# An attention kernel in which GpSimd splits the negated maxima into two bf16 terms, and a norm's shift is four small operations

## The diff under test

The two operations that make nmb move from VectorE to GpSimd, with a semaphore of their own (nmb_ok); VectorE keeps the negated reduction to nm. GpSimd's stream gets the splits of blocks 0, 1 and 2 between its rotations and those of blocks 3 to 7 behind the addition of the output bias. For the norms of the third kind, the shift nb of a group is no longer one operation on two SBUF tensors but four operations on one element per partition each, with the scale as a per-partition scalar operand; the norms of the first kind are left as they were.

```diff
@@ -268,7 +268,7 @@
     swap_ok, cos_ok, sin_ok, rot_ok, hi_ok, rest_ok, mid_ok, low_ok = (
         sem(n) for n in ("swap_ok", "cos_ok", "sin_ok", "rot_ok", "hi_ok", "rest_ok", "mid_ok", "low_ok"))
     part_out = [sem(f"part_out{p}") for p in range(3)]
-    mx_ok, mx_done, nm_ok, m_in = (sem(n) for n in ("mx_ok", "mx_done", "nm_ok", "m_in"))
+    mx_ok, mx_done, nm_ok, nmb_ok, m_in = (sem(n) for n in ("mx_ok", "mx_done", "nm_ok", "nmb_ok", "m_in"))
     sc_ok, p_ok, pv_ok, o_done, rec_ok = (sem(n) for n in ("sc_ok", "p_ok", "pv_ok", "o_done", "rec_ok"))
     own_bias, c_tr, c_sb, wo_ok, x3_ok, ff_ok, y_ok, stored = (
         sem(n) for n in ("own_bias", "c_tr", "c_sb", "wo_ok", "x3_ok", "ff_ok", "y_ok", "stored"))
@@ -406,6 +406,12 @@
                 pool.wait_ge(part_out[2], g * OUT[2])
             pool.tensor_tensor(hml[:, 2, :, :], kc[g % 2], hml[:, 1, :, :], ALU.subtract).then_inc(low_ok, 1)
 
+        def split_maxima(n):
+            pool.wait_ge(nm_ok, n + 1)
+            pool.tensor_copy(nmb[:, n, 0, :], nm[:, n, :]).then_inc(nmb_ok, 1)
+            pool.wait_ge(nmb_ok, 2 * n + 1)
+            pool.tensor_tensor(nmb[:, n, 1, :], nm[:, n, :], nmb[:, n, 0, :], ALU.subtract).then_inc(nmb_ok, 1)
+
         cosines(0)
         cosines(1)
         low(0)
@@ -413,17 +419,22 @@
         cosines(2)
         sines(2)
         rotated(2)
+        split_maxima(0)
         cosines(3)
         rest(2)
         sines(3)
         low(2)
         rotated(3)
+        split_maxima(1)
         rest(3)
+        split_maxima(2)
         low(3)
 
 
         pool.wait_ge(own_in, 16 * (GT + 1))
         pool.tensor_tensor(xo, xo, wo_bias.unsqueeze(1).to_broadcast([P, GROUPS, D]), ALU.add).then_inc(own_bias, 1)
+        for n in range(3, len(BLOCKS)):
+            split_maxima(n)
 
 
     @block.scalar
@@ -632,7 +643,12 @@
             e = LN[ln, g]
             scale_of(e)
             dve.wait_ge(rs_ok, SCALE[ln, g] + 1)
-            dve.scalar_tensor_tensor(nb[:, e, :], mv[:, e, :, 0], -1.0, rs[:, e, :], ALU.mult, ALU.mult).then_inc(nb_ok, 1)
+            if ln == 1:
+                dve.scalar_tensor_tensor(nb[:, e, :], mv[:, e, :, 0], -1.0, rs[:, e, :], ALU.mult, ALU.mult).then_inc(nb_ok, 1)
+            else:
+                for j in range(GT):
+                    last = dve.tensor_scalar(nb[:, e, j:j + 1], mv[:, e, j, 0:1], rs[:, e, j:j + 1], -1.0, ALU.mult, ALU.mult)
+                last.then_inc(nb_ok, 1)
 
         def add_attention(g, halves=range(2)):
 
@@ -739,10 +755,6 @@
 
             dve.wait_ge(mx_done, BLOCK_MAXIMA[n])
             dve.tensor_reduce(nm[:, n, :], pm[:, n, :, :], AX.X, ALU.max, negate=True).then_inc(nm_ok, 1)
-            dve.wait_ge(nm_ok, 3 * n + 1)
-            dve.tensor_copy(nmb[:, n, 0, :], nm[:, n, :]).then_inc(nm_ok, 1)
-            dve.wait_ge(nm_ok, 3 * n + 2)
-            dve.tensor_tensor(nmb[:, n, 1, :], nm[:, n, :], nmb[:, n, 0, :], ALU.subtract).then_inc(nm_ok, 1)
 
         for g in range(GROUPS):
             first_statistics(g)
@@ -946,7 +958,7 @@
                                      kst[0:KROWS, u * HG + h, c * GTOK:c * GTOK + keys], start=True, stop=True)
             elif item[0] == "rows":
                 n = item[1]
-                pe.wait_ge(nm_ok, 3 * n + 3)
+                pe.wait_ge(nmb_ok, 2 * n + 2)
                 last = pe.transpose(ps[0:2 * JA, bank, 0:P // 2].bitcast(BF16), nmb[:, n, :, :].rearrange("p o n -> p (o n)"),
                                     ident_b[:, :])
             elif item[0] == "back":
```

## The computation

```python
def _layernorm(x, axis=-1, eps=1e-05):
    m = jnp.mean(x, axis=axis, keepdims=True)
    v = jnp.var(x, axis=axis, keepdims=True)
    return (x - m) / jnp.sqrt(v + eps)

# softmax attention (16 heads of 16), rope(q), rope(k) before it
scores = jnp.einsum('bnqh,bnkh->bnqk', q, k) / scale
scores = jnp.where(causal, scores, jnp.finfo(scores.dtype).min)
attn = jax.nn.softmax(scores, axis=-1)
ctx = jnp.einsum('bnqk,bnkh->bnqh', attn, v)

x = x + _L0_attn_a_ref(_layernorm(x))      # linear attention
x = x + _L0_ffn_ref(_layernorm(x))
x = x + _L0_attn_b_ref(_layernorm(x))      # softmax attention
x = x + _L0_ffn_ref(_layernorm(x))
```

## The kernel as it stood

| | before |
|---|---|
| time, median of 3 (lowest to highest) | 277.24 us (276.88 to 277.36) |
| the profiled execution: time, span of its slowest core | 278.92 us, 276.8 us |
| spans of the 8 cores | 272.3 to 276.8 us |
| busy, share of the span: PE, DVE, ACT, POOL | 87%, 64%, 48%, 17% |
| chain that ended last: PE, DVE, DMA, ACT, POOL | 56%, 22%, 7%, 7%, 0% |
| of it: DVE, the second bf16 term (line 745) | 2% |

### One profiled run, no edit

The page is one execution under the profiler, slowest core; times in us unless marked ns, Lnnn a source line. Parts: engine busy times, 40 slices in busy tenths (PEclk is TensorE's granted clock), DMA queues, the critical chain, the costliest instruction groups (busy, mean ns, idle before and its releaser), DMA issues.

```text
span 276.8 us, 6744 instructions; the slowest of 8 cores (272.3 to 276.8 us)
## 1 busy us (share of the span) xinstructions
PE 241.8 (87%) x2673; PEld 165.3 (60%) x2673; DVE 178.5 (64%) x465; ACT 133.0 (48%) x218; POOL 47.6 (17%) x37
## 2 busy tenths in 40 slices
PE   0997999999999988698596989899999999899964
PEld 0895478788767664444243556566565666566643
DVE  3531131478817988868879699879889889133225
ACT  2781230031683465734417253566576675754640
POOL 4001000000014345749904203000000000000000
PEclk9998999999999999999959599999999999999989
DMA  5999940000000936602914560000000000000011
GB/s 158 281 282 285 307 172 2 18 1 0 4 0 0 207 80 166 119 0 59 210 22 109 130 149 4 4 3 2 3 3 2 3 4 2 3 0 4 2 38 38
DMA packets 21072, 19.88 MB, mean 72 GB/s; under 512 B 7986, under 2 KB 20018, under 8 KB 20914
## 3 DMA queue, kind: packets, MB, share of 16 engines
q1 hardware_dynamic: 21042, 19.46, 26.9%
HBM read 10.37 MB, written 0.52 MB: 39 GB/s over the span
## 4 chain that ended last, share of the span: by engine, by line
PE 56%; DVE 22%; DMA 7%; ACT 7%; issue 4%; SPq 3%; POOL 0%; DVEq 0%; ACTq 0%
PE ps L987 11%; PE ps L869 11%; PE ps L944 10%; PE ps L1004 7%; DVE pm L704 7%; DMA region_k<-in_disha 6%; DVE ps L701 3%; PE ps L851 3%; PE ps L1035 3%; PE ps L1064 3%; DVE nmb L745 2%; ACT region_p L591 2%; PE ps L923 2%; DVE region_p L677 2%; PE ps L917 1%
## 5 line engine op out<-in xcount | busy, mean ns | idle before, releaser
L591 ACT ACTIVATE region_p<-ps 128x1024 f32<-128x1024 f32 (+3 forms) x96 | 69.1, 772 | 57.0 <-PE ps L987 30.1
L704 DVE TENSOR_REDUCE pm<-ps 128x1 f32<-128x512 f32 x96 | 62.6, 686 | 12.4 <-PE ps L944 12.1
L944 PE MATMUL ps<-region_k,qst 96*32 96x512 bf16 (+3 forms) x640 | 48.6, 368 | 11.8 <-DVE pm L701 7.8
L987 PE MATMUL ps<-qst,region_k 98*128 98x256 bf16 (+7 forms) x384 | 45.3, 243 | 1.2 <-ACT region_p L591 1.1
L987 PEld LDWEIGHTS ps<-qst,region_k 98*128 98x128 bf16 x384 | 33.5, 99 | 12.3 <-ACT region_p L591 5.9
L1004 PE MATMUL ps<-region_p,vu 128*17 128x256 f32 (+7 forms) x768 | 40.0, 329 | 0.2 <-ACT region_p L591 0.2
L701 DVE CUSTOM_DVE_ANT_0 ps<-ps,masks 128x128 f32<-128x128 f32 (+1 forms) x64 | 31.1, 495 | 4.3 <-PE ps L944 3.9
L944 PEld LDWEIGHTS ps<-region_k,qst 96*32 96x32 bf16 x640 | 13.9, 96 | 28.7 <-DVE pm L701 14.4
L1004 PEld LDWEIGHTS ps<-region_p,vu 128*17 128x17 f32 x768 | 20.4, 100 | 17.2 <-issue 2.5
L991 PE MATMUL ps<-mask_k,ident_b 128*128 128x32 bf16 x256 | 28.1, 182 | 0.0
L991 PEld LDWEIGHTS ps<-mask_k,ident_b 128*128 128x128 bf16 x256 | 22.0, 97 | 0.4
(11 more groups left out here) (113 smaller groups left out, 296.9 us busy)
## 6 DMA issues: line engine op xcount, KB each, us to landing
region_k<-hml SPq DMA_DIRECT2D x24, 256.0 KB, 3.4
region_r<-in_rope SPq DMA_DIRECT2D x1, 2048.0 KB, 16.5
x<-in_x SPq DMA_DIRECT2D x3, 512.0 KB, 9.1
qst<-hml SPq DMA_DIRECT2D x24, 64.0 KB, 3.0
region_k<-in_wvT_a SPq DMA_DIRECT2D x1, 1024.0 KB, 14.7
region_k<-in_wkT_a SPq DMA_DIRECT2D x1, 1024.0 KB, 16.3
region_k<-in_woT_a SPq DMA_DIRECT2D x1, 1024.0 KB, 17.7
region_k<-in_wq_a SPq DMA_DIRECT2D x1, 1024.0 KB, 21.4
```

The source lines that it names most:

```text
L591: act.activation(prob[:, s % SLOTS_P, :, off:], ps[:, bank:bank + 2, :].rearrange("p b (h t) -> p (b h) t", t=QB)[:, :, off:], ACT.Exp, sc ...
L704: dve.tensor_reduce(to, bank, AX.X, ALU.max).then_inc(mx_done, 1)
L944: last = pe.matmul(ps[h * COLS:(h + 1) * COLS, bank, 0:keys], qst[0:KROWS, u * HG + h, (j * GT + a) * OT:(j * GT + a + 1) * OT], kst[0:KRO ...
L987: last = pe.matmul(to[:, off:], kst[:, u * HG + h, kb * P:(kb + 1) * P], qst[:, u * HG + h, half * QB + off:(half + 1) * QB], start=True, ...
```

## Measured

New time over old: 1.018, so slower.

The changed kernel takes 282.02 us (median of 4 runs, 280.94 to 283.94) against 277.24 us: a ratio of 1.018 with a 95% interval of 1.0135 to 1.0224. It is slower by about 1.8%, or 4.8 us. All times and ratios leave out the executions in a slower state, in which the cores of one die had a lower granted clock (291.96 to 307.64 us: two of the kernel before, four of the experiments). The profiled execution took 282.11 us; its eight cores have spans of 277.3 to 280.3 us, where those of before had 272.3 to 276.8 us.

What follows compares the result with a forecast made beforehand. TensorE, in fixed order, was taken to stand still for VectorE, whose two-tensor operations wait for GpSimd. The 3.3 us gained is spent at block 3; later blocks leave about half a microsecond: 276.7 us, range 274.6 to 279.2.

Steps and rivals of the forecast that it cites:

- the later shift: Later norm shift on two SBUF tensors, on the chain: four short operations, about 0.45 us, should give back 1.6 us.
- block 3's wait: Block 3's split queues behind the bias addition: its transpose falls to 165.6 us instead of 164.83, spending the 3.3 us gained.
- The earlier shift: Earlier norm shift: gives about nothing, since VectorE's next two-tensor operation meets GpSimd anyway.
- Blocks 1 and 2: Splits queued behind GpSimd's addition and next subtraction: block 1's transpose about 1 us sooner, block 2 gains about 0.7 more.
- The loop is then 3.3 us ahead: Ahead of block 3, the later shift's 1.6 us and the gains of blocks 1 and 2 put the loop 3.3 us ahead.
- The way to the other side: Bias addition no earlier, its input arriving by queued transfers; TensorE's 4 us wait outweighs gains: 279 us; chance of slower 0.33.
- Later blocks: Blocks after 3: VectorE, bounding the loop, is freed of 0.4 us each; TensorE waits some 0.3 us longer for GpSimd.

## Looking back

### Why the prediction was wrong

The prediction was 276.7 us, between 274.6 and 279.2, half a microsecond faster. The kernel took 282.02 us, 4.8 us slower than before. Two steps failed: the later shift gave back nothing, and block 3's wait, put at 0.8 us net (a transpose at 165.6 instead of 164.83 us), cost 4.63 us at that transpose and more behind it, through the clock, which the sum left out.

**The main cause.** GpSimd's stream has block 3's split behind the addition of the output bias, which waits for transfers until some 12 us after GpSimd's last work (13.23 us on core 4). TensorE takes its items in a fixed order and stands still at that block's transpose, for 5.30 us (core 1) to 7.82 us (core 4). With that one split moved ahead of the addition the kernel took 275.17 us instead of 282.02; with the same wait put into the kernel before, and nothing else changed, that kernel took 283.7 us instead of 277.3. The order is the cause, shown both ways. The wait costs twice, by its length and by what it does to the clock: windows of core 1 of the changed kernel (length, then busy us of PE, PEld, DVE, ACT, POOL, then the granted clock):

```profile
158.00:162.00 4.00, 2.57 (x56) 1.54 (x48) 3.69 (x10) 1.90 (x3) 0.00 (x0) 1.00 0.63 149
162.00:166.00 4.00, 0.00 (x0) 0.00 (x0) 0.00 (x0) 0.00 (x0) 2.58 (x3) 0.88 0.01 3
166.00:170.00 4.00, 3.76 (x41) 2.12 (x45) 2.15 (x6) 1.30 (x2) 0.09 (x1) 0.50 0.01 1
170.00:174.00 4.00, 4.00 (x66) 2.27 (x62) 3.35 (x9) 0.97 (x2) 0.00 (x0) 0.76 0.00 0
```

In the second window everything but GpSimd stands still, and in the third TensorE runs at half its clock. From block 3's transpose to block 4's takes 12.64 us, 1.3 us more than before.

Point by point:

- *The later shift lies on the chain and gives back 1.6 us.* This step failed. The operation did shrink from 2.10 to 0.58 us, but the products that follow wait for the transfers of the rotated keys and queries as well, which land at the same time as before (112.4 us on core 1). The time won became idle time of TensorE. Behind it the granted clock fell to 0.50, and four products that had taken 1.98 us took 3.50. With the small shift alone the kernel's first block of maxima ended 1.5 us later and the time was 0.34% longer (0.08% to 0.60%). In the kernel with the splits well placed, putting the slow shift back took 2.9 us off, 275.17 to 272.25 us; 1.2 us of that came behind block 7's transpose, far from the shift. That the clock is the price in this stage is shown within one run, where three unused products filled the idle time: six cores kept the full clock and ended this stage at 74.8 to 75.6 us, two lost it and ended at 77.2 and 77.3 us.
- *The earlier shift gives nothing, because VectorE's next operation on two tensors meets GpSimd anyway.* This held. On core 1 the addition behind it began at 98.19 us, 53.0 us after the copy that ends the linear layer, against 98.00 us, 52.7 us after it. For TensorE it was not nothing: the products of group 2's keys began at 98.33 instead of 99.41 us, and its idle time before the queries doubled, from 1.26 to 2.51 us. Two of the three unused products that kept the clock up on six cores stood there.
- *Blocks 1 and 2: their transposes come 1 us and a further 0.7 us sooner.* Right in kind, a little small: the stretch from block 0's transpose to block 1's shrank from 15.88 to 14.44 us, and that from block 1's to block 2's from 11.25 to 10.21 us (stage times are medians over the eight cores).
- *The loop is then 3.3 us ahead, and block 3's wait only spends this.* The mechanism was seen, the queueing behind the bias addition, but the term was mis-sized. The lead was 0.70 us at block 2's transpose, since the shift's 1.6 us had turned into a loss of 1.64. So the bias addition ended 0.85 us sooner and not 3.3, and the transpose came 4.63 us later than before. That the addition follows the lead was right: with block 3 split ahead of it and the shift left slow the lead at block 2's transpose was 2.3 us, and the addition ended 2.9 us sooner. The distance to make up was read on core 0, where the addition ended 3.50 us after block 3's transpose; the median of the eight cores is 4.65 us.
- *The way to the other side: the bias addition comes no earlier, 279 us.* This is nearly what happened, and its time was too low: 4.1 us of wait, less the 1.3 us that the later blocks were to give, makes 280.0 us and not 279, and there was no term for the clock behind the wait, 1.3 us by block 4's transpose.
- *Later blocks give VectorE's 0.4 us each, less 0.3 us of longer waiting.* About right in its net: from block 4's transpose to block 7's takes 59.68 us against 60.36, while the kernel before with only the wait added has 60.35.

The terms, by the medians of the stages: +1.64 us to block 0's maxima, -2.34 from there to block 2's transpose, +5.33 to block 3's, +1.30 to block 4's, -2.06 from there to the end; together +3.87 us at the end. Part of the last gain, 1.4 us behind block 7's transpose, is not VectorE's: the kernel with only the wait added has 1.0 us of it too, and in both the clock from 250 to 270 us is 1.00 (0.99 on one core), where before most cores have 0.91. On the single cores of all the runs that stage takes 38.8 to 39.1 us where the mean clock from there to the end was 0.98 or more, and 39.7 to 41.0 us where it was 0.91 to 0.96. Why the clock holds there is left open.

The waits that the change took away were read rightly. The Trainium skill (SBUF — State Buffer, section "SBUF: two separate sides") says that a VectorE operation on two SBUF inputs and a GpSimd operation that reads SBUF exclude each other for the whole instruction; the trace agrees, with 2.80 us for 8 elements beside a GpSimd addition of 2.88 us. Moving both terms to GpSimd and splitting block 3 ahead of the bias addition, with the shift left slow, gave 272.25 us, 1.8% faster than before: the split was the good half of the change. More than VectorE's waits went with it: the mean clock from 142 to 160 us is 0.74 to 0.81 before and 0.95 to 1.00 on six of eight cores then. What that was worth by itself is not shown.

The Trainium skill (TensorE: Matmul & The Clock Gate, section "What's actually happening") ties the engine's clock to how busy it has been. The trace agrees: 0.50 of the full rate, that is 1.2 GHz, right behind the waits; 1.00 on six of eight cores where three unused products filled most of the idle time; and 1.00 on all eight from 160 to 180 us with block 3's wait taken out.

### What to carry to other kernels

A small operation moved to an idle engine inherits that engine's order: before moving it, look at what stands ahead of it in that stream and what this waits for, and price the wait where the consumer takes its items in a fixed order. Time won on one engine is only won if the next step waits for nothing else; where it waits for a transfer that lands when it did, the gain is idle time, and idle time on TensorE can cost clock in the stage behind it. Cores that run the same program and spread in a stage are a sign to read the granted clock per core.

### What the runs showed of the hardware that was not expected

- Four operations on one element per partition, with a scalar from SBUF, took 0.20 us each and 0.58 us together, undisturbed while a GpSimd operation of 2.4 us ran; one operation on two SBUF tensors took 2.0 to 2.1 us there.
- GpSimd's conversion and subtraction of 128x8 took 0.19 and 0.20 us, about what VectorE needs (0.17 us each when undisturbed).
- The clock falls on some cores and not on others with the same program. Where it fell mattered as much as how long: core 1 of the kernel with the small shift alone and core 2 of the one with three unused products both have a mean clock of 0.94 from 98 to 128 us. The first lost it at 104 to 112 us and ended the stage 0.2 us later than the kernel before, the second at 116 to 120 us and ended it 2.2 us later.
